# Expanding destination rows by selection products, in the edge stage of a graph network

**Profiler page.** The page is one execution under the profiler, slowest core; times in us unless marked ns, Lnnn a source line. Parts: engine busy times, 40 slices in busy tenths (PEclk is TensorE's granted clock), DMA queues, the critical chain, the costliest instruction groups (busy, mean ns, idle before and its releaser), DMA issues. The chain is left out here.

```text
span 6505.9 us, 82830 instructions
## 1 busy us (share of the span) xinstructions
PE 4564.3 (70%) x28079; PEld 3710.7 (57%) x28079; DVE 3935.4 (60%) x10760; ACT 2700.7 (42%) x5827; POOL 2941.3 (45%) x3036
## 2 busy tenths in 40 slices
PE   0541366666666667756666777776778779999996
PEld 0431144444444457756656666665666667888885
DVE  4999533333333358821115888887888886666663
ACT  0010011111111112133335777766777766766764
POOL 1000576767676701000005666656666646555551
PEclk9555555555555578889998999888998989999997
DMA  3001811111111112222224555544554543333331
GB/s 70 1 1 45 70 11 10 10 10 10 10 10 10 10 36 66 72 82 87 85 88 130 153 157 156 155 141 137 152 156 151 156 140 99 100 99 98 99 98 42
DMA packets 439426, 523.62 MB, mean 80 GB/s; under 512 B 201897, under 2 KB 334611, under 8 KB 438803
## 3 DMA queue, kind: packets, MB, share of 16 engines
q1 hardware_dynamic: 331219, 374.11, 19.0%
q0 software_dynamic: 94976, 133.29, 10.6%
q10 hardware_dynamic: 12768, 10.44, 0.5%
HBM read 332.02 MB, written 193.16 MB: 81 GB/s over the span
## 5 line engine op out<-in xcount | busy, mean ns | idle before, releaser
L2639 POOL DMA_INDIRECT l_row<-scratch_xa,fast_rho_i x1176 | 1142.5, 972 | 1556.6 <-POOLq L133 773.4
L2735 ACT ACTIVATE l_norm<-l_pre,l_mean 128x128 f32<-128x128 f32 x2352 | 937.2, 480 | 139.2 <-DVE l_mean L2807 139.2
L2653 PE MATMUL l_psY<-l_hot,l_row 128*128 128x171 f32 (+1 forms) x3528 | 632.8, 333 | 243.0 <-DVE l_hot L2780 163.1
L2657 PE MATMUL l_psY<-l_diag,l_xt 128*128 128x128 f32 x4704 | 651.7, 297 | 211.2 <-DMA l_xt<-scratch_xa 109.2
L2653 PEld LDWEIGHTS l_psY<-l_hot,l_row 128*128 128x128 f32 x3528 | 581.3, 207 | 307.8 <-DVE l_hot L2780 180.8
L2657 PEld LDWEIGHTS l_psY<-l_diag,l_xt 128*128 128x128 f32 x4704 | 615.1, 210 | 247.9 <-issue 230.9
L2639 POOL DMA_INDIRECT l_row<-scratch_xb,fast_rho_i x588 | 588.5, 1001 | 361.9 <-issue 162.6
L2668 PE MATMUL l_psO<-k_w_conv,l_yT 128*128 128x128 f32 x4704 | 701.1, 293 | 0.0
L2120 POOL DMA_INDIRECT g_row<-scratch_rows,fast_src_i x588 | 555.9, 945 | 288.4 <-issue 153.3
L2668 PEld LDWEIGHTS l_psO<-k_w_conv,l_yT 128*128 128x128 f32 x4704 | 588.9, 197 | 143.2 <-issue 143.2
L2791 DVE TENSOR_TENSOR l_pre<-l_psO,l_xt 128x1024 f32<-128x1024 f32 x294 | 358.9, 1221 | 479.3 <-PE l_psO L2668 479.2
(11 more groups left out here) (308 smaller groups left out, 8071.6 us busy)
## 6 DMA issues: line engine op xcount, KB each, us to landing
l_xt<-scratch_xa SPq DMA_DIRECT2D x196, 512.0 KB
scratch_xa<-f_xo SPq DMA_DIRECT2D x98, 512.0 KB
scratch_xb<-l_xo SPq DMA_DIRECT2D x98, 512.0 KB
l_xt<-scratch_xb SPq DMA_DIRECT2D x98, 512.0 KB
scratch_xa<-l_xo SPq DMA_DIRECT2D x98, 512.0 KB
l_row<-scratch_xa,fast_rho_i POOLq DMA_INDIRECT x1176
scratch_rows<-q_row ACTq DMA_DIRECT2D x14, 728.0 KB
j_row<-scratch_rows SPq DMA_DIRECT2D x14, 728.0 KB
```

The costliest lines, as they stand in the source:

```text
L2639: pool.indirect_dma_start(row[h][:, b, :], None, T[old][:, :], bass.IndirectOffsetOnAxis(ap=F["rho_i"][:, s:s + 1], axis=0)).then_inc(rows ...
L2653: t.matmul(y[:, CUT[b]:CUT[b + 1]], row[k % 3][:, b, :], hot[h][:, b, 0:wide_of(b)], start=b % 3 == 0, stop=False, skip_group_check=True)
L2657: last = t.matmul(y[:, s * P:(s + 1) * P], xt[k % 3][:, s, :], diag[h][:, s, :], start=False, stop=s % 4 == 3, skip_group_check=True)
L2735: last = nc.scalar.activation(norm[h][:, s, :], pre[h][:, s, :], ACT.Identity, bias=mn[:, 1, s:s + 1], scale=mn[:, 5, s:s + 1])
```

**Starting point.**

| what | us |
|---|---|
| time, median of 3 runs (lowest to highest) | 6495.13 (6484.51 to 6504.61) |
| the profiled execution, its own time | 6507.73 |
| its span | 6505.9 |
| edge stage: first transpose, last transpose | 733.2, 2298.2 |
| read-back of `sq` into `self1`: issued | 712.5 |
| DMA engines 0.9 busy or more | about 713 to 781 |

**Task.**

```python
h = jnp.maximum(_layernorm(x, axis=-1), 0.0)
x = x + _L0_gnn_ref(h, edge_index, ...)      # edge stage
h = jnp.maximum(_layernorm(x, axis=-1), 0.0)
x = x + _L1_gnn_ref(h, ..., edge_index, 3)   # encoder, three layers, decoder

def _L0_gnn_ref(x, edge_index, W1, b1, W2, b2):
    xs, xd = x[src], x[dst]
    def reflection(a, b):
        return jax.nn.relu(jnp.concatenate([a, b], axis=1) @ W1.T + b1) @ W2.T + b2
    F_s = householder(reflection(xs, xd))
    F_d = householder(reflection(xd, xs))
    L_sd = -jnp.einsum('eki,ekj->eij', F_s, F_d)
    ...
    msg_s = coef[:, None] * jnp.einsum('eij,ej->ei', L_sd, xd)
    out = x - jnp.zeros_like(x).at[src].add(msg_s) - jnp.zeros_like(x).at[dst].add(msg_d)
```

**Patch.**

`phase_meet` no longer gathers the destination rows. The key of every edge, transposed, is stored in DRAM by the table phase (`keyrow`); per group, SyncE loads it, repeated on all partitions, with the 18 numbers of the group's own nodes (`near`: the first 128 nodes of each sixth, `far`: the other 43). VectorE compares the keys with the partition's number (`pcol`), which gives a selection matrix, and PE multiplies that with the nodes, in two products for each slot. ScalarE copies the result behind the source rows. The neighbours of the destination are left out, and with them the second of the two counts that `phase_verdict` compares; the first is compared with 1. PE's turn now works on five groups at once, the row buffers are six deep and `hot` is three deep. The table `rows` has 128 more rows, which `phase_rows2` sets to zero.

```diff
...
+            v.tensor_scalar(F["pcol"][:, :], K["trash"][:, 0:2], -float(z.TRASH), None, ALU.add)
...
+            pe.wait_ge(keys_ready, 1)
+            for m, (c, n) in enumerate(parts):
+                if m >= 2:
+                    pe.wait_ge(keyT_ready, m - 1)
+                t.transpose(psK[m % 2][0:n, :], F["key"][:, c:c + n], K["ident"][:, :]).then_inc(keyT_ps, 1)
...
+            for m, (c, n) in enumerate(parts):
+                act.wait_ge(keyT_ps, m + 1)
+                if m >= 2:
+                    act.wait_ge(key_stored[m % 2], 16 * (m // 2))
+                nc.scalar.activation(keyT[m % 2][0:n, :], psK[m % 2][0:n, :], ACT.Copy).then_inc(keyT_ready, 1)
...
+            for m, (c, n) in enumerate(parts):
+                sp.wait_ge(keyT_ready, m + 1)
+                sp.dma_start(T["keyrow"][c:c + n, :], keyT[m % 2][0:n, :]).then_inc(key_stored[m % 2], 16)
...
+            sp.wait_ge(none_ready, 1)
+            sp.dma_start(T["rows"][z.NP:z.NP + P, :], none[:, :]).then_inc(none_stored, 16)
...
-    G, SL = z.G, z.G * BK
+    G = z.G
+    RR = 6
+    FD = D0 + 2
+    HI = 43
     with ExitStack() as ctx:
         sb = lambda n, s, d: ctx.enter_context(nc.sbuf_tensor("g_" + n, s, d))
         sem = cleared_after(nc, ctx, "g_")
-        row = [sb(f"row{h}", [P, BK, 2, TW], F32) for h in range(3)]
-        rowT = [sb(f"rowT{h}", [2 * TW, BK, P], F32) for h in range(2)]
+        row = [sb(f"row{h}", [P, BK, TW + FD], F32) for h in range(RR)]
+        near = [sb(f"near{h}", [P, BK, FD], F32) for h in range(3)]
+        far = [sb(f"far{h}", [HI, BK, FD], F32) for h in range(3)]
+        keyb = [sb(f"keyb{h}", [P, BK * P], F16) for h in range(3)]
+        pick = [sb(f"pick{h}", [P, BK * P], F32) for h in range(2)]
+        pick_far = [sb(f"pick_far{h}", [HI, BK * P], F32) for h in range(2)]
+        rowT = [sb(f"rowT{h}", [TW + FD, BK, P], F32) for h in range(2)]
...
-        rows_ready = [sem(f"rows_ready{h}") for h in range(3)]
+        psB = ctx.enter_context(nc.psum_tensor("g_psB", [P, 512], F32))
+        psF = psB[:, 0:8 * D0].rearrange("p (s f) -> p s f", f=D0)
+        psE = psB[:, 256:256 + BK * FD].rearrange("p (b f) -> p b f", f=FD)
...
+            for k in range(G):
+                h = k % 3
+                if k >= 3:
+                    sp.wait_ge(pick_ready, k - 2)
+                    sp.wait_ge(ends_ps, k - 2)
+                sp.dma_start(keyb[h][:, :], T["keyrow"][k * BK:(k + 1) * BK, :].rearrange("s p -> (s p)").partition_broadcast(P)).then_inc(keys_ready[h], 16)
+                for a in range(2):
+                    first = k * 1024 + a * 512
+                    nodes = T["rows"][first:first + 3 * 171, :].rearrange("(b q) f -> q b f", q=171)
+                    sp.dma_start(near[h][:, 3 * a:3 * a + 3, :], nodes[0:P, :, 0:FD]).then_inc(nodes_ready[h], 16)
+                    sp.dma_start(far[h][:, 3 * a:3 * a + 3, :], nodes[P:P + HI, :, 0:FD]).then_inc(nodes_ready[h], 16)
             sp.wait_ge(reread, 16)
 
         @block.gpsimd
         def _(pool):
             for k in range(G):
-                h = k % 3
-                if k >= 3:
-                    pool.wait_ge(row_used, k - 2)
-                    pool.wait_ge(rowT_ps, k - 2)
+                h = k % RR
+                if k >= RR:
+                    pool.wait_ge(row_used, k - RR + 1)
+                    pool.wait_ge(rowT_ps, k - RR + 1)
                 for b in range(BK):
                     c = k * BK + b
-                    for a, name in ((0, "src_i"), (1, "dst_i")):
-                        pool.indirect_dma_start(row[h][:, b, a, :], None, T["rows"][:, :],
-                                                bass.IndirectOffsetOnAxis(ap=F[name][:, c:c + 1], axis=0)).then_inc(rows_ready[h], 16)
+                    pool.indirect_dma_start(row[h][:, b, 0:TW], None, T["rows"][:, :],
+                                            bass.IndirectOffsetOnAxis(ap=F["src_i"][:, c:c + 1], axis=0)).then_inc(rows_ready[h], 16)
 
         @block.tensor
         def _(pe):
             t = nc.tensor
 
+            def ends(k):
+                pe.wait_ge(pick_ready, k + 1)
+                pe.wait_ge(nodes_ready[k % 3], 64 * (k // 3) + 64)
+                if k >= 1:
+                    pe.wait_ge(ends_ready, k)
+                if k >= 6:
+                    pe.wait_ge(acc_ready, k - 5)
+                for b in range(BK):
+                    t.matmul(psE[:, b, :], pick[k % 2][:, b * P:(b + 1) * P], near[k % 3][:, b, :], start=True, stop=False)
+                    last = t.matmul(psE[:, b, :], pick_far[k % 2][:, b * P:(b + 1) * P], far[k % 3][:, b, :], start=False, stop=True)
+                last.then_inc(ends_ps, 1)
+
+            def turn_rows(k):
+                pe.wait_ge(rows_ready[k % RR], (k // RR + 1) * 16 * BK)
+                pe.wait_ge(ends_ready, k + 1)
+                if k >= 1:
+                    pe.wait_ge(rowT_ready, k)
+                for b in range(BK):
+                    last = t.transpose(psT[:, b, :], row[k % RR][:, b, :], K["ident"][:, :])
+                last.then_inc(rowT_ps, 1)
+
+            def first_product(k):
+                pe.wait_ge(rowT_ready, k + 1)
+                if k >= 1:
+                    pe.wait_ge(hid_ready, k)
+                for q, n in ((0, 4), (4, 2)):
+                    last = t.matmul(psH[:, q:q + n, :].rearrange("p j n -> p (j n)"), K["w_ref"][0:TW + FD, :],
+                                    rowT[k % 2][:, q:q + n, :].rearrange("p j n -> p (j n)"), start=True, stop=True)
+                last.then_inc(hid_ps, 1)
+
+            def second_product(k):
+                pe.wait_ge(hid_ready, k + 1)
+                if k >= 1:
+                    pe.wait_ge(vec_used, k)
+                for b in range(BK):
+                    last = t.matmul(psV[:, b, :], hid[k % 2][:, b, :], K["w_ref_out"][:, :], start=True, stop=True)
+                last.then_inc(vec_ps, 1)
+
             def sums(k):
-                h = k % 2
                 pe.wait_ge(msg_ready, k + 1)
                 pe.wait_ge(hot_ready, k + 1)
                 if k >= 1:
                     pe.wait_ge(sumT_ready, k)
                 for b in range(BK):
-                    last = t.matmul(psA[:, CUT[b]:CUT[b + 1]], msg[h][:, b, :], hot[h][:, b, 0:wide_of(b)], start=b % 3 == 0, stop=True, skip_group_check=True)
+                    last = t.matmul(psA[:, CUT[b]:CUT[b + 1]], msg[k % 2][:, b, :], hot[k % 3][:, b, 0:wide_of(b)], start=b % 3 == 0, stop=True, skip_group_check=True)
                 last.then_inc(sum_ps, 1)
 
-            def turn(k):
-                h = k % 2
+            def turn_sums(k):
                 pe.wait_ge(sumT_ready, k + 1)
+                pe.wait_ge(ends_ready, min(k + 5, G))
                 if k >= 1:
                     pe.wait_ge(acc_ready, k)
-                at = sumT[h][:, :].rearrange("f (p s) -> f s p", s=8)
+                at = sumT[k % 2][:, :].rearrange("f (p s) -> f s p", s=8)
                 for s in range(8):
                     last = t.transpose(psF[:, s, :], at[:, s, :], K["ident"][0:D0, 0:D0])
                 last.then_inc(turned_ps, 1)
 
-            for k in range(G + 2):
+            for k in range(G + 5):
+                if 3 <= k < G + 3:
+                    second_product(k - 3)
+                if 4 <= k < G + 4:
+                    sums(k - 4)
+                if k >= 5:
+                    turn_sums(k - 5)
                 if k < G:
-                    h = k % 2
-                    pe.wait_ge(rows_ready[k % 3], (k // 3 + 1) * 32 * BK)
-                    if k >= 1:
-                        pe.wait_ge(rowT_ready, k)
-                    for b in range(BK):
-                        last = t.transpose(psT[:, b, :], row[k % 3][:, b, :, :].rearrange("p a f -> p (a f)"), K["ident"][:, :])
-                    last.then_inc(rowT_ps, 1)
+                    ends(k)
                 if 1 <= k < G + 1:
-                    sums(k - 1)
-                if k >= 2:
-                    turn(k - 2)
-                if k < G:
-                    pe.wait_ge(rowT_ready, k + 1)
-                    if k >= 1:
-                        pe.wait_ge(hid_ready, k)
-                    for q, n in ((0, 4), (4, 2)):
-                        last = t.matmul(psH[:, q:q + n, :].rearrange("p j n -> p (j n)"), K["w_ref"][0:2 * TW, :],
-                                        rowT[h][:, q:q + n, :].rearrange("p j n -> p (j n)"), start=True, stop=True)
-                    last.then_inc(hid_ps, 1)
-                    pe.wait_ge(hid_ready, k + 1)
-                    if k >= 1:
-                        pe.wait_ge(vec_used, k)
-                    for b in range(BK):
-                        last = t.matmul(psV[:, b, :], hid[h][:, b, :], K["w_ref_out"][:, :], start=True, stop=True)
-                    last.then_inc(vec_ps, 1)
+                    turn_rows(k - 1)
+                if 2 <= k < G + 2:
+                    first_product(k - 2)
 
...
```

(137 more changed lines are left out.)

16 lines of the change are left out of this document (4 added, 12 removed).

**Predicted.** PE was to bound the changed edge stage: 103 turns of 10.3 us make 1,061 us; 1,585 - 1,061 - 50 gives 474 us less, so 6,030 us, range 5,930 to 6,230.

**Effect.** Change in run time: +180.9%.

| | us |
|---|---|
| before, median of 4 runs | 6499.87 (6484.51 to 6504.66) |
| after, median of 4 runs | 18251.55 (18243.34 to 18254.46) |
| ratio, 95% interval | 2.8089 (2.8038 to 2.8141) |
| span of the profiled execution after | 18248.0 |

The forecast was 6,030 us, in a range of 5,930 to 6,230. The windows of the changed kernel show where the time is. A line has the window and its length; the busy time, with the number of instructions, of PE, PE's weight loads, VectorE, ScalarE and GpSimd; the mean granted clock, the DMA share and GB/s. The first window is the edge stage, the second the node stage, the third the encoder and the three layers, and the fourth is new.

A forecast was written before the change was run, and what follows sets the result against it.

The forecast's parts named there:

- the shorter verdict: In the verdict after the edge stage: its saving and the longer table stage were taken to roughly cancel.
- 474 us less: Whole kernel: the edge stage's 1,585 us, less 1,061 us for the new turns and 50 us for the later start.
- Fewer gathers and PE as the bound: Edge stage: gathers halve to 7.4 us a group; 12 added products bring PE to 17 us, making it the bound.
- The turn before: Edge stage of the old kernel: 98 groups one after another, 16.50 us each, 1,585 us in all.
- One handover of 1.0 us stays in each turn: Edge stage, between first and second product: PE still waits for ScalarE's 1.0 us from one turn to the next.
- VectorE at 8.1 us a turn: Edge stage: VectorE's 6.2 us plus two selections of 0.92 us each, together 8.1 us, not the bound.
- A start about 50 us later, behind the read-back: Start of edge stage: new loads queue behind the square factors' read-back until about 781 us, delaying the first turn 50 us.
- With so few gaps PE should be granted the faster clock: Edge stage: PE's granted clock was to rise from 0.53 to the node stage's 0.90.
- 17 us of work become 9.1 at the faster clock, 10.3 us a turn with the handover: Edge stage: PE work scaled by one product's 0.231 to 0.123 us; 1.0 us handover and small waits added.
- The prediction's way to slower: Edge stage: clock stays at 0.53, PE needs 18 us a turn, kernel about 6,820 us; chance of slower 0.10.

**Why the prediction was wrong.**

**The main cause: the general route ran, 11,586 us of the 11,752 us.** The general route is a second way through the whole network, for any list of edges. Both kernels hold it, and it runs only when the flag `slow` is set at the end of `phase_verdict`. The prediction took "the shorter verdict" for a few microseconds that cancel against the longer table stage. The verdict is a switch, though, and the change altered when it closes. A neighbour count had to equal its counterpart before and has to be 1 now; one node of the input is linked to itself and counts 2. The changed kernel with such edges left out of the test took 6665.4 us instead of 18251.55, and the old kernel with nothing but the new test took 18108.8 instead of 6508.1. Both lines of the test stood in the diff. The step that failed was to price them by their instructions and not by what they decide.

**The edge stage was forecast wrong as well: without the general route the change cost about 165 us, where 474 us less had been forecast.** A turn is one pass of PE's program, with one step for each of several groups. From 1500 to 2150 us PE's work in a turn rose from 11.2 to 16.6 us, its waiting fell from 5.0 to 1.0 us, and the clock that was to halve the work nearly stayed where it was (0.53 before, 0.58 after). Step by step:

- *Fewer gathers and PE as the bound:* right. GpSimd waited 10 us in a turn of 17.29 us, and PE was busy 613 of 650 us. The forecast of about 17 us of work at the lower clock came out partly by luck. A turn that ran wholly at 0.50 held 18.0 us of work (871.07 to 890.08 us), as the 24 selection instructions took 0.27 us each there and not 0.231. Most turns held less, 16.3 us in the one from 1803.79 us, because part of the selection products ran at the faster level.
- *The turn before:* 16.50 us was given for each group, but 98 of them would be 1,617 us and not the 1,585 us that the sum starts from. The mean turn was 16.12 us, so the sum's figure was the better one.
- *One handover of 1.0 us stays in each turn* (PE, after the first product of the network, waits for ScalarE before the second): right, 0.99 us. With the first product put ahead of the selection products it went away; the mean turn fell from 17.38 to 15.99 us and the kernel took 6521.67 us, 0.19% above the kernel before.
- *VectorE at 8.1 us a turn:* too high and harmless, 7.2 us (267.48 us for 37 turns). The two selections took 0.62 and 0.66 us, not 0.92.
- *A start about 50 us later, behind the read-back:* right. The first selection product began at 780.9 us, after a wait for the load of `far`; the first transpose before was at 733.2 us.
- *"With so few gaps PE should be granted the faster clock":* this step failed. The clock was 0.58. The 0.90 that it was taken from was that of 100 us of the node stage, with other instructions; the whole of that stage ran at 0.81 (2345 to 2780 us). Removing the gap alone left it at 0.58, though PE then had no idle time in 650 us (6521.67 us for the kernel). Exchanging weights and streamed columns in the selection products alone gave 0.64 to 0.66 (6549.68 us). Both edits together gave 1.00 from about 830 us to about 1,230 us in one trace and to about 1,190 us in another, and some 0.55 after that (6303.31 us, and 6326.52 us as the median of four executions; the kernels with exchanged operands leave the copied destination rows incomplete, with the same count of products). So few gaps were not enough.
- *17 us of work become 9.1 at the faster clock, 10.3 us a turn with the handover:* too small. With the operands exchanged a turn at 1.00 took 10.21 us without the handover, and 11.46 us in the one turn that had it and ran wholly at 1.00 (831 to 843 us). The forecast scaled all of the work by one product, 0.231 to 0.123 us. But two selection instructions went from 0.54 to 0.33 us only, and the turning of the sums took 1.05 us at either level.

The prediction's way to slower, a clock that stays down, 18 us a turn and 6,820 us, comes near this stage: 17.38 us in the mean and 6665.4 us without the general route. It had been given a chance of one in ten.

The stage adds up. It began 47.7 us later and took 1,722 us to the start of the verdict (780.9 to 2503.2 us) where it took 1,593 us (733.2 to 2326.0 us): 177 us. Of the 129 us by which the stage itself is longer, 119 are its 97 turns, at 17.35 us in the mean where they took 16.12. The verdict's own work is 6 us shorter (8.6 instead of 14.8 us up to the flag). That leaves 171 us, beside the 165 us measured with the general route switched off.

What stays open is what the clock follows in this stage. Idle time and the exchange of the operands both bear on it and neither settles it; the exchange also changed the numbers that are computed with, which no run took apart. Why the same turns ran at 1.00 and later at 0.55 was not found.

**What to carry to other kernels.**

When a diff touches a test, a count or a flag, ask first what hangs on it and whether the input has a case that falls on the other side. Here one node in 100,000 brought 11,586 us. The profile of the kernel before has no row on the general route's tiles, because the route is compiled in and did not run, so its price has to be looked for in the code.

Do not take a faster clock from another stage as the reward for a full PE: look at which instructions ran where the clock was up, and price the forecast at both levels, each kind of instruction by itself. And take a mean over many turns: from 1500 to 2150 us single turns of the changed kernel took from 17.2 to 19.0 us.

**What the runs showed of the hardware.**

A full PE need not get the faster clock. Within one turn of the changed kernel the short windows are, in order: second product; sums; turning of the sums and most of the selection products; the rest of these; transposes; first product. Each line has the window and its length; the busy time, with the number of instructions, of PE, PE's weight loads, VectorE, ScalarE and GpSimd; the granted clock, the DMA share and GB/s.

```profile
1803.79:1806.49 2.70, 2.70 (x13) 2.63 (x13) 0.00 (x0) 0.00 (x0) 0.00 (x0) 0.50 0.00 0
1806.49:1810.01 3.52, 3.52 (x13) 1.62 (x12) 3.07 (x13) 0.00 (x0) 0.42 (x1) 0.50 0.00 0
1810.01:1813.55 3.54, 3.54 (x25) 3.31 (x24) 2.99 (x12) 1.01 (x1) 2.62 (x4) 0.98 0.07 8
1813.60:1815.76 2.16, 2.16 (x10) 2.00 (x9) 0.00 (x0) 0.00 (x0) 1.62 (x2) 0.50 0.15 12
1815.76:1817.16 1.40, 1.40 (x7) 0.80 (x7) 1.21 (x2) 0.43 (x2) 0.94 (x1) 0.50 0.16 34
1817.16:1820.10 2.94, 2.93 (x5) 1.17 (x4) 0.00 (x0) 0.80 (x1) 0.00 (x0) 0.50 0.47 82
```

PE was busy throughout all six. The clock rose to the 2.4 GHz level after the sums, which stream 170 or 171 columns per weight load of 16, and fell back to 1.2 GHz while the selection products, which load 128 columns to stream 18, were running. A pair of their instructions starts every 0.33 us at the faster level and every 0.54 us at the slower one. In about every seventh turn, 19.01 us long, it did not rise at all:

```profile
871.07:890.08 19.01, 18.02 (x67) 13.16 (x67) 7.20 (x26) 3.25 (x5) 5.67 (x6) 0.50 0.13 20
```

The clock column does not hold where the stage begins, after PE had stood idle. It reads 1.00 from 800 to 820 us, yet the second product there takes 2.77 us, as it does at 1803.79 us, where the column reads 0.50 (with the exchanged operands, at 1.00, it took 1.42 us):

```profile
800.00:820.00 20.00, 19.01 (x64) 14.21 (x64) 8.25 (x28) 3.03 (x5) 5.46 (x6) 1.00 0.19 28
```

```profile
807.22 2.77 PE L2211 MATMUL g_psV<-k_w_ref_out,g_hid 128*128 128x32 f32 x12 [0.99 <-ACT g_hid L2278]
```

So the stage began at the slower level; by the lengths of the instructions the first rise came during the first sums, which began at 824.3 us.

The faster level can hold over many turns and then be lost with PE never idle. With the operands exchanged and the handover gone it lasted from about 830 to about 1,230 us in one trace, and to about 1,190 us in another.

The Trainium skill, in "TensorE: Matmul & The Clock Gate", section "What's actually happening", says that the gate is set by how busy PE has recently been, and that it has two states. The two levels agree with these rows (0.50 and 0.98). PE's busy time as the profile counts it does not tell which of them is granted here: it was 650 of 650 us at 0.58 with the first product moved ahead of the selection products, and 200 of 200 us at both 1.00 and 0.55 with the operands exchanged as well.
